# A transformer layer on eight cores: first query tile's causal mask as matmuls, first norm in halves, a new instruction order

## The chip, the cores and the metric

One Trainium2 chip, eight cores, one launch. Each core computes half of the query tokens of one of four sequences, on its own, with no exchange between cores. The metric is the device time of the slowest core in microseconds (us), median of several runs.

## What is computed

```python
x = x + layernorm(attention(layernorm(x)))     # x: 4 sequences, 1024 tokens, 256 features, fp32
x = x + layernorm(ffn(layernorm(x)))

def attention(x):                              # 16 heads of 16
    q = x @ W_DQ.T @ W_UQ.T                    # low-rank in form; W_DQ, W_UQ are 256 x 256
    ckv = x @ W_DKV.T                          # 64 features
    k, v = ckv @ W_UK.T, ckv @ W_UV.T
    scores = where(causal, q @ k.T / 4, -inf)
    return softmax(scores) @ v @ W_O.T + b_O

def ffn(x):                                    # two Hadamard transforms (fwht), signs and scales
    x = fwht(x * SU_ug) / 64
    x = silu(x @ W_gate.T * s_gate) * (x @ W_up.T * s_up)      # 1024 wide
    return fwht(x * SU_dp) / 64 @ W_down.T * s_dp
```

## The kernel before

**Tiles.** A core holds all 1024 keys of its sequence as four key tiles of 256 (each two token tiles of 128) and its own 512 queries as four query tiles of 128. Its queries are every second token, so query tile `qt` sees the first `2*(qt+1)` blocks of 128 keys; the last two of them lie on the diagonal and need the mask. The first query tile has only those two.

**Stages.** Per key tile: load x, first layer norm (`ln1 sums` on DVE, `ln1 root` on POOL, then `ln1 norm` on DVE for tile 0 and `ln1 apply` on ACT for the others), transposes on PE (`xt`) and a copy by ACT (`xt copy`), then the projections `q`, `ckv`, `k`, `v`. `q` uses the product of the two query weights, which PE computes once (`wq`, line 1278). Queries and keys are cut into three bf16 parts (`hi` and `cast` on ACT, `mid` on DVE, `low` on POOL), and DMAs issued by SP stack strips of these parts into `q_stack` and `k_stack` (`strips`, line 857): six strips for a tile's queries, six for its keys. Per query tile: `sa` computes scores row-wise (lines 1367 and 1370, masks by line 1374), DVE reduces them to row maxima (`row`, line 1146), PE transposes the maxima (`mt`, line 1381), they are cut into three parts and loaded into further rows of `q_stack` (`max load`). Then `st` computes the transposed scores less the maxima (line 1393), ACT takes the exponential (`exp`, line 1059), POOL masks diagonal blocks (`clip`, lines 904 and 906: a clamp to finite values and a product with a 0/1 mask, each 128 x 256), PE multiplies with the values (`pv`, line 1410). After the output projection `wo` and two norms comes the FFN of that tile: `x2t`, `had`, `gu` (line 1449), `dn` (line 1461).

**The weights of the FFN's down projection** are Hadamard-transformed on the chip: twelve `mix` steps on POOL (line 936: three stages of four), one matmul stage `wd` (line 1287), scaling on ACT and POOL. A stage of `mix` opens when the stage before is done.

**Order.** Each engine runs a program written out beforehand by a list scheduler in the file (`Plan`). An operation may be picked once everything that it needs has been placed. Among the operations of an engine that can start within `SLACK[engine]` ns of the earliest, the one with the lowest due time is picked. Due times come from constants: `WINDOWS` for the streams of PE, with the steps that follow an operation of PE on other engines (`hi`, `cast`, `low`, `strips`, `clip`) taking its due time; `MIX_FROM` and `MIX_STEP` for the `mix` steps (`MIX_FROM + MIX_STEP * i`, where `i` counts `signs`, `signed` and then the twelve steps); `D_FROM`, `LATER_FROM` and `LATER_STEP` for loads that are not needed early; `EARLY` is the order of the first twelve loads on SP. `took` holds the cost that the scheduler assumes for an operation. `CAPS` limits how many of the eight PSUM banks one kind of result may hold. On the chip each engine then runs its list strictly in order, waiting on semaphores. `WARM_UP` names operations of PE that have matmuls of zeros, 512 columns each, put in front of them (line 1272).

**One detail of the first norm.** For a key tile, DVE takes the statistics of both token tiles, aggregates them, adds epsilon; then POOL takes one root for both; then DVE normalises both. PE's first transpose waits for the first normalised token tile.

## Time and profile before

| | us |
|---|---|
| runs of the kernel | 155.46, 157.29, 157.78 |
| median | 157.29 |
| the profiled execution, its time | 157.22 |
| its span on the slowest core (core 7) | 155.4 |
| spans of cores 0 to 6 | 152.4, 152.2, 152.4, 151.6, 152.6, 152.2, 151.3 |

| engine, core 7 | busy us | share of the span |
|---|---|---|
| PE (TensorE matmul) | 143.3 | 92% |
| PEld (TensorE weight load) | 114.2 | 73% |
| DVE (VectorE) | 95.1 | 61% |
| ACT (ScalarE) | 75.6 | 49% |
| POOL (GpSimd) | 83.6 | 54% |

Rows of a timeline give the start and the length in us, then engine, line, operation, output<-input, shape and the number of instructions merged; in brackets the idle time of the engine before it and what ended it. Rows of groups end with busy time in us, the mean of one instruction in ns, and the idle time before them with its releasers. SPq is the queue of SyncE, which issues the DMAs. A busy PE is modelled: matmuls are pipelined.

### The profile page before, as it was taken

Reading aid. Unit: us, or ns where it says so; the run is one execution under the profiler, and the core shown is the slowest. Engines: PE = TensorE matmul, PEld = TensorE weight load, DVE = VectorE, ACT = ScalarE, POOL = GpSimd, SP = SyncE. Lnnn points to the kernel's source line nnn. Section 1 sums busy time; section 2 is a strip of 40 time slices with the busy share of each in tenths; the row PEclk is TensorE's granted clock in tenths of the full one; section 3 lists DMA queues with packets and bytes.
Section 4 is the critical chain, followed back from the end, with each engine's and each line's share of the span. In section 5 each row is a group of like instructions: output and inputs, shape, how many; then the busy total and the mean of one; then the engine's idle time right before and its main releaser. Section 6 shows DMA issues by size and latency. Waiting matters only on the chain.

```text
span 155.4 us, 4623 instructions; the slowest of 8 cores (151.3 to 155.4 us)
## 1 busy us (share of the span) xinstructions
PE 143.3 (92%) x1827; PEld 114.2 (73%) x1827; DVE 95.1 (61%) x235; ACT 75.6 (49%) x196; POOL 83.6 (54%) x156
## 2 busy tenths in 40 slices
PE   6799599939999999999999999999999999999980
PEld 2366367637654775699789777999999999899960
DVE  1462115839879979977799999766002137843353
ACT  3018935440684774624891671429989502202200
POOL 1236799999399597997863533305566603210011
PEclk9999999996999999999999999999999999999998
DMA  3776985454341699602100000000000000010000
GB/s 100 212 237 160 234 197 137 114 151 122 95 58 17 166 314 343 128 17 72 37 4 2 4 4 0 0 5 4 4 0 4 4 4 0 0 67 0 4 34 34
DMA packets 12825, 12.01 MB, mean 77 GB/s; under 512 B 1758, under 2 KB 10878, under 8 KB 12798
## 3 DMA queue, kind: packets, MB, share of 16 engines
q1 hardware_dynamic: 12804, 11.72, 28.3%
q8 instruction: 15, 0.25, 0.7%
q14 instruction: 6, 0.05, 0.1%
HBM read 6.16 MB, written 0.52 MB: 43 GB/s over the span
## 4 chain that ended last, share of the span: by engine, by line
PE 80%; ACT 6%; DVE 4%; DMA 4%; issue 3%; POOL 1%; POOLq 0%; DVEq 0%
PE psum_X L1449 19%; PE psum_X L1393 11%; PE psum_X L1410 11%; PE psum_X L1367 10%; PE psum_X L1461 7%; PE psum_X L1374 3%; PE psum_X L1435 2%; PE psum_X L1420 2%; PE psum_X L1272 2%; PE psum_X L1336 2%; PE psum_X L1320 2%; DMA xk<-x_keys 2%; PE psum_X L1308 2%; PE psum_X L1287 2%; PE psum_X L1278 2%
## 5 line engine op out<-in xcount | busy, mean ns | idle before, releaser
L1146 DVE TENSOR_REDUCE row_max<-psum_X 128x1 f32<-128x512 f32 (+3 forms) x76 | 45.2, 652 | 5.0 <-PE psum_X L1374 4.7
L1059 ACT ACTIVATE probs<-psum_X 128x512 f32<-128x512 f32 x80 | 37.7, 590 | 13.5 <-PE psum_X L1393 12.4
L1449 PE MATMUL psum_X<-hx,wug 128*128 128x128 f32 x256 | 31.7, 278 | 0.0
L1449 PEld LDWEIGHTS psum_X<-hx,wug 128*128 128x128 f32 x256 | 30.1, 192 | 0.9 <-issue 0.4
L906 POOL TENSOR_TENSOR probs<-probs,keep 128x256 f32<-128x256 f32 x32 | 23.3, 729 | 2.7
L1367 PE MATMUL psum_X<-k_stack,q_stack 96*64 96x512 bf16 (+1 forms) x160 | 21.8, 353 | 2.6 <-DMA q_stack<-q_parts 2.6
L904 POOL TENSOR_SCALAR probs<-probs 128x256 f32<-128x256 f32 x32 | 12.9, 402 | 18.0 <-ACT probs L1059 17.9
L1393 PE MATMUL psum_X<-q_stack,k_stack 99*128 99x128 bf16 (+1 forms) x320 | 20.0, 214 | 0.2 <-ACT probs L1059 0.2
L1393 PEld LDWEIGHTS psum_X<-q_stack,k_stack 99*128 99x128 bf16 x320 | 17.3, 98 | 3.6 <-issue 2.2
L1410 PE MATMUL psum_X<-probs,v_ones 128*32 128x128 f32 (+1 forms) x640 | 19.1, 264 | 0.0
L1410 PEld LDWEIGHTS psum_X<-probs,v_ones 128*32 128x32 f32 x640 | 15.9, 110 | 3.5 <-issue 2.0
L1086 ACT ACTIVATE tanh_g<-psum_X,ffn_constants 128x128 f32<-128x128 f32 x32 | 9.1, 369 | 17.6 <-PE psum_X L1449 17.6
L1367 PEld LDWEIGHTS psum_X<-k_stack,q_stack 96*64 96x64 bf16 x160 | 9.2, 113 | 8.9 <-issue 4.8
L1461 PE MATMUL psum_X<-wd,hT 128*128 128x256 f32 x64 | 14.7, 380 | 0.0
L1461 PEld LDWEIGHTS psum_X<-wd,hT 128*128 128x128 f32 x64 | 11.8, 190 | 1.4
L1374 PE MATMUL psum_X<-masks,ident 128*64 128x128 bf16 (+2 forms) x88 | 12.1, 257 | 0.0
L1272 PE MATMUL psum_X<-zeros 128*128 128x512 bf16 x31 | 11.0, 478 | 1.2 <-DVE zeros L1093 1.2
L1225 DVE SCALAR_TENSOR_TENSOR tanh_g<-tanh_g,psum_X 128x512 f32<-128x512 f32 x8 | 5.5, 684 | 10.6 <-ACT tanh_g L1086 10.6
L882 POOL TENSOR_TENSOR rstd_lnf<-var_eps_lnf,minus_half 128x1 f32<-128x1 f32 x4 | 2.2, 547 | 17.6 <-DVE var_eps_lnf L1110 17.6
L1176 DVE STREAM_TRANSPOSE xk<-psum_X 128x128 f32<-128x128 f32 x16 | 5.0, 311 | 10.0 <-PE psum_X L1410 10.0
L913 POOL TENSOR_TENSOR xk<-xk,rden 128x64 f32<-128x64 f32 x16 | 4.5, 291 | 7.2 <-DVE rden L1179 7.2
L882 POOL TENSOR_TENSOR rstd_lna<-var_eps_lna,minus_half 128x1 f32<-128x1 f32 x4 | 2.2, 559 | 9.4 <-DVE var_eps_lna L1110 9.4
(99 smaller groups left out, 196.8 us busy)
## 6 DMA issues: line engine op xcount, KB each, us to landing
k_stack<-k_parts SPq DMA_DIRECT2D x24, 128.0 KB, 2.8
q_stack<-q_parts SPq DMA_DIRECT2D x24, 64.0 KB, 2.4
xk<-x_keys SPq DMA_DIRECT2D x4, 256.0 KB, 6.7
wd<-w_down_t SPq DMA_DIRECT2D x2, 512.0 KB, 6.7
wug<-w_gate_t SPq DMA_DIRECT2D x2, 512.0 KB, 8.3
wug<-w_up_t SPq DMA_DIRECT2D x2, 512.0 KB, 9.4
probs<-w_q SPq DMA_DIRECT2D x1, 512.0 KB, 6.5
xr<-x_own SPq DMA_DIRECT2D x2, 256.0 KB, 8.6
```

Source lines behind the costliest of these rows:

```text
L904: nc.gpsimd.tensor_scalar(diagonal, diagonal, FINITE, 0.0, ALU.min, ALU.max).then_inc(clipped, 1)
L906: nc.gpsimd.tensor_tensor(diagonal, diagonal, keep[:].unsqueeze(1).broadcast_to((P, QUAD, G)), ALU.mult).then_inc(clipped, 1)
L1059: nc.scalar.activation(probs[:, slot, h:h + heads, first:WIDTH], scores, ACT.Exp, scale=DH ** -0.5)\
L1086: last = nc.scalar.activation(tanh_g[:, n % 2, cols], psum[bank][:, cols], ACT.Tanh, scale=scales_ug[:, JT + jt:JT + jt + 1])
L1146: nc.vector.tensor_reduce(of[:, columns], src[:, 0:pairs * keys].rearrange("p (i n) -> p i n", i=pairs), AX_X, ALU.max).then_inc(psum_take ...
L1272: nc.tensor.matmul(dst[:], zeros[:, 0:P], zeros[:], start=True, stop=True)
L1367: last = nc.tensor.matmul(to[:, 0:CK * whole].rearrange("p (a n) -> p a n", a=whole), queries, k_stack[0:KS, a:a + whole, at], start=(i == ...
L1374: last = nc.tensor.matmul(diagonal, ident16[:, G * h:G * (h + 1)], mask.unsqueeze(1).broadcast_to((P, pairs, P)), start=False, stop=True, ...
L1393: last = nc.tensor.matmul(dst[:, width * i:width * (i + 1)], k_stack[0:KM, kt // TK, at, P * (kt % TK):P * (kt % TK + 1)], q_stack[0:KM, q ...
L1410: last = nc.tensor.matmul(psum[bank][32 * h:32 * (h + 1), first:WIDTH], v_ones[:, kt, col:col + 32], probs[:, slot, h, first:WIDTH], start ...
L1449: last = nc.tensor.matmul(psum[bank][:, WIDTH * jj:WIDTH * (jj + 1)], wug[:, c, j0:j0 + P], hx[:, qt, c], start=(c == 0), stop=(c == DT - 1))
L1461: last = nc.tensor.matmul(psum[bank][:, 0:D], hT[:, qt % HIDDEN_SLOTS, jt], wd[:, jt, :], start=(jt == 0), stop=(jt == JT - 1))
```

## The change

It does five things. `CLIPPED_FROM = 1`: for the first query tile, each group of four heads' transposed scores gets one more matmul, an identity times the transposed mask repeated for the four heads (256 columns, accumulated onto the scores), and the two POOL instructions of `clip` go; the other three query tiles keep `clip`. The first key tile's norm runs token tile by token tile: sums, root and normalisation each in two halves. The fourth key tile's `ln1 apply` is placed only after the second one's `xt copy`. Two costs in `took` rise (`ln1 apply` 560 to 1010, `cast` 290 to 350). And the constants that set the order are others: windows, slacks, bank limits, the order of the early loads, and the warm-up matmuls (31 in all before, 37 after).

```diff
@@ -49,6 +49,7 @@
 EPS = 1e-5
 MASKED = -3.0e38
 FINITE = 3.0e38
+CLIPPED_FROM = 1
 
 F32 = mybir.dt.float32
 BF16 = mybir.dt.bfloat16
@@ -78,32 +79,32 @@
 
 
 WINDOWS = {
-    "project": [(-2716.3, -7090.4), (-4755.5, -5249.6), (-2039.4, -4227.4), (770.5, 2447.9)],
-    "values": [(4114.1, 7404.9), (849.2, 1882.0), (3346.6, -2175.7), (-11329.3, -11286.3)],
-    "maxima": [(-2127.0, -4553.6), (-395.1, -4784.5), (-1874.1, -555.9), (-73.4, 797.2)],
-    "scores": [(-2436.5, -4409.8), (-2119.3, -2154.1), (491.1, 1522.9), (501.7, -1173.9)],
-    "context": [(-3948.9, 2114.9), (-1796.6, 5687.2), (-11156.0, 1610.0), (-664.4, -1717.4)],
-    "ffn": [(3746.0, 7282.6), (1213.6, 3744.3), (545.0, 5518.8), (-2083.0, -11067.4)],
+    "project": [(-7001.5, -10663.2), (-6537.8, -6563.3), (-4310.7, -6228.5), (-1769.1, 102.0)],
+    "values": [(-1214.5, 10299.3), (872.6, 6684.9), (614.3, -6784.6), (-13656.3, -15971.6)],
+    "maxima": [(-5629.2, -6882.5), (-2767.9, -3817.2), (-654.9, -2337.5), (-1096.4, 1484.0)],
+    "scores": [(-932.0, -3531.9), (-1587.1, -2186.4), (-547.0, 1998.1), (1411.4, -4541.6)],
+    "context": [(-3327.4, -110.4), (-1470.7, 3584.2), (-8751.0, -2926.6), (-595.8, -5285.6)],
+    "ffn": [(1404.7, 14918.1), (4169.7, -594.1), (224.5, 2029.8), (-2267.4, -7321.7)],
 }
-FOLD_FROM, FOLD_STEP = 1815.3, 140.1
-MIX_FROM, MIX_STEP, LATER_FROM, D_FROM = -405.1, -248.2, -212.4, -468.8
-EARLY = [("x load", 0), ("id load",), ("uq load",), ("x load", 1), ("x load", 2), ("wdkv load",), ("mask load",), ("x load", 3), ("uv load",), ("kv load",), ("ones load",), ("h load",)]
-LATER_STEP = 22.1
-IDENT_FROM = 394.2
-STAY = 947.8
-SLACK = {"PE": 23.0, "ACT": 186.0, "DVE": 111.0, "Pool": 272.0, "SP": 1670911.0, "FFN": 1000000000.0}
+FOLD_FROM, FOLD_STEP = 1259.2, 446.4
+MIX_FROM, MIX_STEP, LATER_FROM, D_FROM = -1954.2, -1006.1, -1616.7, -1881.0
+EARLY = [("x load", 0), ("id load",), ("uq load",), ("x load", 1), ("wdkv load",), ("x load", 3), ("x load", 2), ("kv load",), ("h load",), ("ones load",), ("uv load",), ("mask load",)]
+LATER_STEP = 166.2
+IDENT_FROM = 666.4
+STAY = 1925.3
+SLACK = {"PE": 75.0, "ACT": 118.0, "DVE": 124.0, "Pool": 1823379.0, "SP": 774.0, "FFN": 1000000000.0}
 
 
 TAIL = {"PE": 205.0, "ACT": 140.0, "DVE": 125.0, "Pool": 95.0, "SP": 100.0}
 SWITCH = 95.0
 PERIOD, BUSY = 3413.0, (0.76, 0.44)
 
-WARM_UP = {("xt", 0): 9, ("xt", 1): 5, ("xt", 2): 2, ("ckv", 0): 2, ("q", 1, 0): 5, ("wq",): 3, ("v", 0, 0): 2, ("v", 1, 0): 1, ("v", 2, 0): 1, ("v", 3, 0): 1}
+WARM_UP = {("xt", 0): 16, ("xt", 1): 2, ("xt", 2): 6, ("ckv", 2): 4, ("ckv", 3): 1, ("q", 1, 0): 2, ("v", 1, 0): 5, ("v", 2, 0): 1}
 
 ROWS = {"sa": 0.72, "st": 0.76, "k": 0.5, "v": 0.5}
 TILES = {"pv": "128x32", "sa": "128x64", "ckv": "128x64", "k": "64x128", "v": "64x128"}
 
-CAPS = {"sa": 4, "st": 4, "gu": 7, "pv": 3}
+CAPS = {"sa": 3, "st": 3, "gu": 3, "pv": 6}
 
 NOT_BEFORE = ("mix", "signs", "signed", "w load", "g load", "s load", "s spread", "o load", "xr load", "d load", "more ones load")
 
@@ -237,7 +238,7 @@
         return pairs_joined(op[4]) * op[4] / 0.96 + 66
     if kind == "st":
         w, heads = WIDTH - first_query(op[1], op[3]), heads_shared(op[1], op[3])
-        return heads * w / 2.4 + 4 * heads
+        return heads * (w + G * (op[1] < CLIPPED_FROM)) / 2.4 + 4 * heads
     if kind == "exp":
         return heads_shared(op[1], op[3]) * (WIDTH - first_query(op[1], op[3])) / 1.2 + 54
     if kind == "pv":
@@ -260,7 +261,7 @@
         "wq": 1730, "wd": 880,
         "xt copy": 480, "hi": 278, "ckv copy": 180, "v copy": 282,
         "wq copy": 800, "wd scale": 850, "max hi": 160, "max cast": 510, "signed": 1140,
-        "ln1 sums": 1050, "ln1 norm": 650, "ln1 apply": 560, "mid": 350, "cast": 290, "join": 128, "max rest": 200,
+        "ln1 sums": 1050, "ln1 norm": 650, "ln1 apply": 1010, "mid": 350, "cast": 350, "join": 128, "max rest": 200,
         "gate": 610, "up": 610, "dn sums": 770, "dn centre": 540, "add": 420,
         "mix": 1220, "signs": 1440, "share": 330, "keep": 250, "clip": 1250, "ident": 250, "low": 630, "max low": 310, "ln1 root": 600, "lna root": 600, "lna shift": 800,
         "lnx root": 600, "lnf root": 600, "wd fold": 1360,
@@ -349,7 +350,7 @@
     if kind in ("ln1 root", "ln1 norm"):
         return [({"ln1 root": "ln1 sums", "ln1 norm": "ln1 root"}[kind],) + rest]
     if kind == "ln1 apply":
-        return [("ln1 root", a)]
+        return [("ln1 root", a)] + [("xt copy", a - 2)] * (a > 2)
     if kind == "xt":
         return [("ln1 apply" if a else "ln1 norm", a), ("id load",)]
     if kind == "xt copy":
@@ -381,7 +382,7 @@
         return [("exp",) + rest + (0,), ("keep",)]
     if kind == "pv":
         kts = KEY_GROUPS[a][rest[2]]
-        return [("clip", a, rest[1], kt) for kt in kts if kt >= DIAGONAL[a]] + [("exp",) + rest[:2] + last_scores(a, kt) for kt in kts] + [("v copy",) + divmod(kt, TK) for kt in kts]
+        return [("clip", a, rest[1], kt) for kt in kts if a >= CLIPPED_FROM and kt >= DIAGONAL[a]] + [("exp",) + rest[:2] + last_scores(a, kt) for kt in kts] + [("v copy",) + divmod(kt, TK) for kt in kts]
     if kind == "turn":
         return [("pv",) + rest + (len(KEY_GROUPS[a]) - 1,)]
     if kind == "share":
@@ -445,7 +446,7 @@
     if kind == "mt":
         return [(step,) + rest for step in ("join", "max hi", "max rest", "max cast", "max low", "max load")]
     if kind == "st":
-        return [("exp",) + rest] + [("clip",) + rest[:3]] * (rest[2] >= DIAGONAL[rest[0]])
+        return [("exp",) + rest] + [("clip",) + rest[:3]] * (rest[0] >= CLIPPED_FROM and rest[2] >= DIAGONAL[rest[0]])
     if kind == "pv":
         if rest[2] < len(KEY_GROUPS[rest[0]]) - 1:
             return []
@@ -946,14 +947,17 @@
                     last.then_inc(dp_folded, 1)
                 if kind == "ln1 root":
                     a, = rest_
-                    pool.wait_ge(summed["ln1"], turn[("ln1 sums",) + rest_] + 1)
                     tiles = slice(TK * a, TK * (a + 1))
+                    if not a:
+                        for t in range(TK):
+                            pool.wait_ge(summed["ln1"], t + 1)
+                            root("ln1", slice(t, t + 1))
                     if a:
+                        pool.wait_ge(summed["ln1"], turn[("ln1 sums",) + rest_] + TK)
                         nc.gpsimd.tensor_scalar(minus_mean1[:, tiles], mv["ln1"][:, tiles, 0], -1.0, None, ALU.mult).then_inc(scaled_mean, 1)
-                    root("ln1", tiles)
-                    if a:
+                        root("ln1", tiles)
                         pool.wait_ge(scaled_mean, 2 * rooted_ln1 + 1)
-                        pool.wait_ge(rooted["ln1"], n + 1)
+                        pool.wait_ge(rooted["ln1"], n + TK)
                         nc.gpsimd.tensor_tensor(minus_mean1[:, tiles], minus_mean1[:, tiles], rstd["ln1"][:, tiles], ALU.mult)\
                           .then_inc(scaled_mean, 1)
                         rooted_ln1 += 1
@@ -1119,16 +1123,17 @@
                 if kind == "ln1 sums":
                     a, = rest_
                     dve.wait_ge(xk_loaded[a], 16)
-                    tiles = range(TK * a, TK * (a + 1))
-                    for t in tiles:
-                        last = moments("ln1", t, xk[:, t, :])
-                    done = step_done(last)
-                    dve.wait_ge(dve_done, done)
-                    aggregate("ln1", slice(TK * a, TK * (a + 1)))
+                    groups = [range(TK * a, TK * (a + 1))] if a else [range(t, t + 1) for t in range(TK)]
+                    for tiles in groups:
+                        for t in tiles:
+                            last = moments("ln1", t, xk[:, t, :])
+                        done = step_done(last)
+                        dve.wait_ge(dve_done, done)
+                        aggregate("ln1", slice(tiles.start, tiles.stop))
                 if kind == "ln1 norm":
                     a, = rest_
-                    dve.wait_ge(rooted["ln1"], turn[("ln1 root",) + rest_] + 1)
-                    for t in range(TK * a, TK * (a + 1)):
+                    for t in range(TK):
+                        dve.wait_ge(rooted["ln1"], t + 1)
                         nc.vector.tensor_scalar(xk[:, t, :], xk[:, t, :], mv["ln1"][:, t, 0:1], rstd["ln1"][:, t:t + 1],
                                                 ALU.subtract, ALU.mult).then_inc(xn_ready[a], 1)
                 if kind == "mid":
@@ -1386,12 +1391,16 @@
                         pe.wait_ge(max_loaded[qt], 16 * 2)
                         if qt % 2 == 0:
                             pe.wait_ge(ones_loaded[qt // 2], 16)
-                    first, heads = first_query(qt, kt), heads_shared(qt, kt)
+                    first, heads, masks = first_query(qt, kt), heads_shared(qt, kt), qt < CLIPPED_FROM
                     width = WIDTH - first
                     for i in range(heads):
                         at = QUAD * quad + h + i
                         last = nc.tensor.matmul(dst[:, width * i:width * (i + 1)], k_stack[0:KM, kt // TK, at, P * (kt % TK):P * (kt % TK + 1)],
-                                                q_stack[0:KM, qt, at, first:WIDTH], start=(i == 0), stop=True, skip_group_check=True)
+                                                q_stack[0:KM, qt, at, first:WIDTH], start=(i == 0), stop=not masks, skip_group_check=True)
+                    if masks:
+                        diagonal = dst[:, 0:heads * width].rearrange("p (h n) -> p h n", h=heads)[:, :, 0:G]
+                        last = nc.tensor.matmul(diagonal, ident16[:], mask_t.unsqueeze(1).broadcast_to((P, heads, G)),
+                                                start=False, stop=True, skip_group_check=True)
                     last.then_inc(psum_filled[bank], 1)
                 if kind == "pv":
 
@@ -1401,7 +1410,7 @@
                         if quad == 0 and kt >= DIAGONAL[qt]:
                             wait_taken(pe, "v", *divmod(kt, TK))
                         wait_taken(pe, "st", qt, quad, *last_scores(qt, kt))
-                        if kt >= DIAGONAL[qt]:
+                        if qt >= CLIPPED_FROM and kt >= DIAGONAL[qt]:
                             pe.wait_ge(clipped, 2 * (turn["clip", qt, quad, kt] + 1))
                     for kt in KEY_GROUPS[qt][j]:
                         slot, first = probs_slot(qt, quad, kt)[0], first_query(qt, kt)
```

## Rows read from the trace of the kernel before

**Rows 1.** Table by stretch, core 7: busy PE, PEld, DVE, ACT, POOL; clock; DMA

```profile
0.00:34.00 34.00, 26.83 (x191) 17.13 (x193) 13.60 (x41) 16.77 (x46) 22.19 (x42) 1.00 0.65 172
34.00:38.00 4.00, 4.00 (x60) 3.51 (x54) 3.80 (x8) 0.28 (x1) 4.00 (x4) 0.57 0.48 129
...
60.00:148.00 88.00, 88.00 (x1259) 77.35 (x1252) 55.68 (x135) 43.41 (x112) 40.32 (x79) 1.00 0.09 24
```

**Rows 2.** Spans and mean granted clocks of three cores

```profile
core 0: 152.4 us, clock 0.999
...
core 5: 152.2 us, clock 0.994
...
core 7: 155.4 us, clock 0.984
```

**Rows 3.** Timeline of PE: two rows of core 7, two of core 5

```profile
29.48 0.66 PE L1298 MATMUL psum_X<-first_weights,xk 128*128 128x128 f32 x4
...
44.63 0.27 PE L1381 MATMUL psum_X<-first_weights,row_max_thrice 128*48 128x128 f32 x1
...
29.45 0.66 PE L1298 MATMUL psum_X<-first_weights,xk 128*128 128x128 f32 x4
...
41.47 0.27 PE L1381 MATMUL psum_X<-first_weights,row_max_thrice 128*48 128x128 f32 x1
```

**Rows 4.** List of waits of core 7 (total, times, longest), PE's longest

```profile
PE psum_X L1367 <- DMA q_stack<-q_parts: 2.6, 1, 2.6
```

**Rows 5.** SP, core 7: a wait; key strips issued 20 to 32 us

```profile
SPq L857 <- ACT q_parts L1019: 1.9, 1, 1.9
...
L857 SPq DMA_DIRECT2D k_stack<-k_parts x7: 582/586/2797, 23.6 to 31.5; - x7
```

**Rows 6.** Core 7: chain that ended last, group of warm-up loads, timeline

```profile
26.26 0.11 PE psum_X L1374 x2
...
L1272 PEld LDWEIGHTS psum_X<-zeros 128*128 128x128 bf16 x31 | 3.3, 116 | 5.2 <-issue 2.9 <-DVE zeros L1093 1.2
...
41.99 0.97 PE L1393 MATMUL psum_X<-q_stack,k_stack 99*128 99x64 bf16 x20
```

**Rows 7.** Groups by line, core 7; then the idle before L1410, 40 to 56

```profile
L1146 DVE TENSOR_REDUCE row_max<-psum_X 128x1 f32<-128x512 f32 (+3 forms) x76 | 45.2, 652 | 5.0 <-PE psum_X L1374 4.7 <-PE psum_X L1367 0.2
...
L906 POOL TENSOR_TENSOR probs<-probs,keep 128x256 f32<-128x256 f32 x32 | 23.3, 729 | 2.7
...
L904 POOL TENSOR_SCALAR probs<-probs 128x256 f32<-128x256 f32 x32 | 12.9, 402 | 18.0 <-ACT probs L1059 17.9
...
  issue: 1.5, 3
```

**Rows 8.** Timeline of PE: three rows of core 7, two of core 0

```profile
1.18 4.02 PE L1272 MATMUL psum_X<-zeros 128*128 128x512 bf16 x9 [1.18 <-DVE zeros L1093]
...
6.30 1.09 PE L1298 MATMUL psum_X<-first_weights,xk 128*128 128x128 f32 x4 [1.10 <-DVE xk L1132]
...
8.46 2.96 PE L1278 MATMUL psum_X<-probs 128*128 128x256 f32 x8
...
8.26 1.99 PE L1278 MATMUL psum_X<-probs 128*128 128x256 f32 x8 [0.85 <-DMA probs<-w_q]
...
40.40 0.27 PE L1381 MATMUL psum_X<-first_weights,row_max_thrice 128*48 128x128 f32 x1
```

**Rows 9.** Timeline of core 7, an apply on ACT and a wait of PE

```profile
16.02 1.09 ACT L1027 ACTIVATE xk<-xk,minus_mean,rstd_ln 128x256 f32<-128x256 f32 x2
...
18.62 0.66 PE L1308 MATMUL psum_X<-xT,first_weights 128*64 128x128 f32 x8 [1.60 <-ACT xT L1014]
```

**Rows 10.** Query strips, core 7, issued 36 to 48 us, then 48 to 60

```profile
DMA to landing us min/median/max: 2.0/2.0/2.1
...
DMA to landing us min/median/max: 7.0/7.4/8.4
```

**Rows 11.** Timeline of core 7, three Hadamard steps on POOL

```profile
19.44 3.72 POOL L936 TENSOR_TENSOR hT<-wd 128x512 f32<-128x512 f32 x3 [0.59 <-DMA wd<-w_down_t]
```

## Prediction

> **What bounds the kernel now.** I read the table by stretch first. PE is busy for 88.00 of the 88.00 us between 60 and 148, but only for 26.83 of the first 34.00; from 34 to 38 it is busy throughout, at a granted clock of 0.57 [rows 1]. So PE sets the end, and an idle or slow PE is found only early. What a new order can give is there; what the change adds to PE's work is paid in full.
>
> Then the list of cores: core 7 spans 155.4 us, core 0 152.4 and core 5 152.2 [rows 2]; no other is above 152.6. The profiled execution took 157.2, core 7's span and 1.8 around it. The timed runs are 155.46, 157.29 and 157.78: their median, 157.29, is this case of one late core, and 155.46 looks like an execution without it. I make the sum against 157.2.
>
> Where core 7 loses its 3 us is found beside core 5. Both start the transposes of the fourth key tile within 0.03 us (29.48, 29.45); the transpose of the second query tile's maxima is at 44.63 on core 7, at 41.47 on core 5 [rows 3]. That is (44.63 - 29.48) - (41.47 - 29.45) = 3.1 us. PE's list of waits says what lies between: 2.6 us on the query strips of that tile [rows 4], after which the clock stands at the lower level, 1.2 GHz, for much of 34 to 38 [rows 1]. Those strips are late at their issuer. SP waits 1.9 us for the first tile's queries and from then on issues strip after strip at 0.586 us each; but one issue of the second tile's keys took 2.797, a stall of 2.2 [rows 5].
>
> **The change part by part.**
>
> *The mask of the first query tile on PE.* Added: 4 quads by 2 key tiles, 8 matmuls of 128 rows and 4*64 = 256 columns in bf16, one behind each group of four scores. The trace has no such matmul; the nearest is the mask of the row maxima, whose two halves of 256 columns take 0.11 us together in the chain [rows 6]. 8*0.11 = 0.9 us. From the other side: if each also paid for its own load of 128 columns, 0.116 as for a warm-up [rows 6], it is 8*0.226 = 1.8. I take 0.9, as the score matmuls around them show hidden loads: 20 of them, each with its own load, took 0.97 us, 0.05 each, less than one load alone [rows 6]. The Trainium skill ("TensorE: Matmul & The Clock Gate", section "The mechanism") says that a weight load overlaps running matmuls only where it goes to another row group; all of these use all the rows, so by that rule the term would be the 1.8. The trace does not follow it: 20 loads of 0.116 would be 2.3 us, and 20 matmuls with them took 0.97 [rows 6].
>
> Removed: 8 clips, 16 instructions on POOL, 8*(0.402 + 0.729) = 9.0 us [rows 7], all between 41 and 50 us. POOL is not the bound; this is worth only what PE waits for it. In front of the products (line 1410) PE's loads idle 1.5 us in three places between 40 and 56 [rows 7], part of it a change of tile mode. So the gain is 0 to 1.5; I take 0.5, one place of the three.
>
> *The first norm in halves, 16 warm-up matmuls in front of its transposes.* PE now idles 1.10 us for the first normalised token tile [rows 8]; halves can give no more than that, and less, as PE will not be free: 9 warm-ups take 4.02 us from 1.18, so 16 at that pace end at 8.3, unless the clock rises on the way. The product of the two query weights comes next. On core 0, where PE was ready in time, it starts at 8.26 on its DMA [rows 8], so that it will start between 8.26 and about 9.4 (8.3 and transposes of 1.09) instead of 8.46. With the clock up by then it takes 1.99 as on core 0, not 2.96 [rows 8]. Its end then moves between 1.2 us earlier and nothing. What that is worth at the end: core 0 is 1.07 us ahead of core 5 at the second transpose of maxima (40.40, 41.47) and yet ends at 152.4 against 152.2 [rows 2, 3, 8]. A lead there is used up in waits for what comes later. I take 0 by itself and count it with the strips.
>
> *A new order, with two costs of ACT raised (apply 560 to 1010, cast 290 to 350) and the fourth tile's apply put behind the second tile's copy.* The trace bears out the first: the two instructions of an apply take 1.09 [rows 9]. Today the fourth tile's apply runs at 16.02, in front of the copy for which PE idles 1.60 [rows 9]. Moving it gives the second tile's queries, keys and strips up to 1.1 us, and an earlier weight product starts the strips sooner by part of the 1.9 that SP waits. SP's slack falls from unlimited to 774 ns, so it no longer sits on a late strip while another is ready. Behind a strip on SP stand all later strips and the loads of the maxima, and the row maxima of the next tile wait for those; nothing else of PE's work is ready by then, so the lateness shows. On every core the gain is between 0 and 1.9; as a lead is mostly lost later, I take 0.8. On core 7 it does more. No order repairs the stall of an issue, but its cost is not linear: core 5 passes the same place with a mean clock of 0.994, core 7 with 0.984 after its 2.6 us of idle [rows 2, 4]. A strip chain earlier by a microsecond, or any other work put there for PE, keeps the clock, and what is left of the wait is lost again later as a lead is. So I take off the whole 3.1; the other end, nothing of it, is rival A.
>
> *The later order and the bank limits* (scores 4 to 3, row maxima 4 to 3, gate and up 7 to 3, products 3 to 6) rearrange work on a PE without idle from 60 to 148 us. I cost them at nothing; the cover is the FFN, which fills PE whenever attention is late. Without that cover, each reduction of the row maxima that PE had to sit out would cost up to DVE's 0.65 us [rows 7]; this stays a bound and no term.
>
> *Sum*: 157.2 - 3.1 - 0.8 + 0.9 - 0.5 = 153.7. With all ends low, 157.2 - 3.1 - 1.9 - 1.5 + 0.9 = 151.6; with all high, 157.2 - 3.1 + 1.8 = 155.9.
>
> **The rivals.**
>
> *A. One core still stops.* For it: the stall is in SP's issue itself, which stays, and two of the three timed runs were above 157. Against it: seven cores of eight passed without losing more than the others. Then 157.2 - 0.8 + 0.9 - 0.5 = 156.8, from 155.3 (the full 1.5 and 1.3 of the strips' gain) to 159.0 (157.2 + 1.8).
>
> *B. Weight loads slip in front of strips: slower.* With SP's slack at 774 ns, an output or FFN weight load goes out whenever no strip is due at once. Price: strips land in 2.0 us when alone and in 7.4 when issued behind the weights [rows 10]. The last strips of the second tile, 5.4 us later, hold PE that much longer: 157.2 + 5.4 + 0.9 - 0.5 = 163.0. It decides once the delay exceeds the 3.5 us that the sum gains. The Trainium skill ("DMA: Bandwidth & Descriptors", "Queues, rings and completion order") says that each DMA engine takes descriptors in ring order; by that rule strips wait for all bytes in front of them, and the trace agrees (7.4 against 2.0). Against it: the due times of the first three tiles' strips, -4.3 and lower (in thousands of the diff's constants), come before those of all such loads, -1.3 to -0.1, so it can happen only in gaps.
>
> *C. The Hadamard steps get in front of the low parts on POOL: slower.* Their due times now run from -4.0 down to -15.0, and those of the second tile's low parts are -6.5; before, it was -0.9 to -3.6 against -4.8 to -5.2. POOL's slack becomes unlimited, so it takes the lowest. Three steps take 3.72 us from 19.44 [rows 11]; all twelve, 14.9, would hold POOL until 34.3, and strips of low parts behind them could not land before 37, with an issue and 2.0 us of landing [rows 5, 10]. PE starts at 33.7 now; 3.3 us later is 157.2 + 3.3 + 0.9 - 0.5 = 160.9. It decides from some ten steps in front; fewer fit into what POOL has free. Against it: the last eight open only when the first four are done, and these wait for their weights until 19.44 [rows 11].
>
> **How the numbers follow.** The forecast, 153.7 (151.6 to 155.9), has 0.56; A 0.26; B 0.10; C 0.08. I call two per cent, 3.1 us, about what a measurement here can tell from no change: faster means below 154.1. Some seven tenths of the forecast's share lie there, 0.39; within: the other 0.17 and A, 0.43; slower: B and C, 0.18. The range, 151.6 to 159.0, takes in the forecast and A and leaves B and C out.
>
> **What would show it.** Right: no wait of PE on strips beyond 1 us and no clock below 0.9 after 12 us on any core; the second transpose of maxima before 41 on all; the weight product in about 2 us; 8 matmuls of 0.11 with the scores; POOL 9 us less busy; eight spans within 1.5 us. Wrong: strips of the second tile that land in over 4 us (B), Hadamard steps ahead of its low parts (C), or PE idle after 60 us, which would show that the FFN no longer covers the attention.

## The result and the profile after

The changed kernel takes 161.91 us (161.34 to 162.55), the kernel before beside it 157.38: a ratio of 1.037, 95% interval 1.031 to 1.043. It is slower, and outside the predicted range. The profiled execution took 161.34. Some executions are in a slower state (one die at a lower clock, or a time over 1.5% above the fastest); ratios and spans here leave them out, the medians of times do not.

Two rows of the changed kernel's page (core 4, its slowest), busy time by engine and the granted clock by slice:

```profile
PE 146.8 (92%) x1841; PEld 114.4 (72%) x1841; DVE 96.0 (60%) x236; ACT 76.3 (48%) x196; POOL 74.7 (47%) x141
...
PEclk9999999969999999999999999999999999999999
```

and two of its list of cores:

```profile
core 1: 155.4 us, clock 1.000
...
core 7: 158.4 us, clock 0.989
```

POOL is 8.9 us less busy than on core 7 before, as worked out. But core 1, at the higher clock throughout, ends 3 us after the good cores of before [rows 2], and six cores end 1.7 us or more after core 1. The table by stretch of core 4 (same columns as [rows 1]):

```profile
30.00:40.00 10.00, 8.26 (x98) 5.77 (x98) 6.92 (x13) 2.59 (x8) 7.37 (x8) 0.83 0.41 94
...
50.00:60.00 10.00, 7.83 (x88) 4.45 (x86) 7.43 (x17) 6.48 (x15) 5.17 (x11) 1.00 0.61 163
60.00:148.00 88.00, 87.90 (x1299) 75.91 (x1298) 55.54 (x132) 43.79 (x110) 37.10 (x75) 1.00 0.10 27
```

PE still has next to no idle time from 60 to 148 (0.1 us). A mark inside that stretch splits the loss: PE's transposes of the first query tile's x2 (line 1426, after 1435). PE's timeline on core 1, first transposes and last products, of the kernel before:

```profile
60.38 0.44 PE L1426 MATMUL psum_X<-first_weights,late 128*128 128x128 f32 x2
...
144.78 2.97 PE L1461 MATMUL psum_X<-wd,hT 128*128 128x256 f32 x13
```

and of the changed kernel:

```profile
60.56 0.44 PE L1435 MATMUL psum_X<-first_weights,late 128*128 128x128 f32 x2
...
148.83 2.32 PE L1470 MATMUL psum_X<-wd,hT 128*128 128x256 f32 x10
```

From the mark to PE's end it is 147.75 - 60.38 = 87.4 us before and 151.15 - 60.56 = 90.6 after. That **tail** is the same on all eight cores to within 0.07 us in both profiles, so one profile measures it. The **front**, up to the mark, varies: 59.6 to 63.7 us with a median of 60.5 before, 60.6 to 64.7 with a median of 63.4 after. So the loss is 2.9 us in the front and 3.2 us in the tail; the median span went from 152.3 to 158.2. From one execution of the kernel before to the next the median of the eight spans scatters by 0.4 us (standard deviation of 28), so a front from one profile is no surer than that.

Up to 28 us PE idles less than before, 3.1 us in the middle of the cores where it was 4.5; from there to the mark it idles more, 4.2 where it was 1.9. It stops in three places there, not every core in each. Three lists of waits, of cores 7, 2 and 4:

```profile
PE psum_X L1372 <- issue: 2.6, 1, 2.6
...
PE psum_X L1372 <- DMA k_stack<-k_parts: 2.7, 1, 2.7
...
PE psum_X L1398 <- DVE row_max L1151: 1.6, 1, 1.6
```

The first is the old stop of [rows 4], at the second tile's row maxima: the list names no releaser, but on core 7 the last query strip of that tile lands at 32.16 and the row maxima begin at 32.25. Six cores now stop there 1.2 us or longer; before, the seven other cores lost 0.2 to 0.8. The second is at the third tile's row maxima. The third has its reason in DVE's queue on core 4:

```profile
55.38 0.48 DVE L1207 SCALAR_TENSOR_TENSOR xr<-attn,rstd_lna,xr 128x256 f32<-128x256 f32 x1 [2.37 <-DMA xr<-x_own]
```

DVE stands 2.37 us for the residual's load, and the row maxima queued behind it keep PE's banks. Timelines of core 7 of the changed kernel, POOL and then SP, and last a row of SP before:

```profile
22.14 3.72 POOL L937 TENSOR_TENSOR hT<-wd 128x512 f32<-128x512 f32 x3
25.93 4.94 POOL L937 TENSOR_TENSOR late<-hT 128x512 f32<-128x512 f32 x4
30.95 4.93 POOL L937 TENSOR_TENSOR hT<-late 128x512 f32<-128x512 f32 x4
35.84 0.66 POOL L967 TENSOR_TENSOR q_parts<-rest,q_parts 128x256 bf16<-128x256 f32 x1
...
42.23 0.67 POOL L967 TENSOR_TENSOR k_parts<-rest,k_parts 128x256 bf16<-128x256 f32 x1 [4.75 <-ACT k_parts L1026]
...
25.68 6.59 SPq L858 DMA_DIRECT2D q_stack<-q_parts  x9
...
43.01 1.84 SPq L858 DMA_DIRECT2D k_stack<-k_parts  x3
...
50.10 0.40 SPq L814 DMA_DIRECT2D xr<-x_own  x1
```

```profile
35.12 1.85 SPq L857 DMA_DIRECT2D k_stack<-k_parts  x3
```

Eleven Hadamard steps in a row now run ahead of the third tile's first low part (35.84). Its last one comes at 42.23; that one waits 4.75 us for ACT, and ACT for a `mid` on DVE that the new order puts behind the second tile's row maxima. So the last three of that tile's key strips are issued from 43.01, where it was 35.12, and the last one lands at 47.7 in the middle of the cores, where it was 37.1. The residual's load is issued behind the fourth tile's query strips, at 47.7 to 50.3; before, seven cores issued it at 45.3 to 46.6 (core 7 at 50.0), ahead of those strips, and DVE nowhere waited for it.

### The profile page after: what moved, and what is told of

The parts are those of the page before. It is cut to its first block, busy times and chain, and to the rows that moved or that the text cites. A ratio compares the mean times of both kernels' runs of the same rounds, so it can differ in the third digit from the quotient of the medians.

```text
span 159.6 us, 4629 instructions; the slowest of 8 cores (155.4 to 159.6 us)
## 1 busy us (share of the span) xinstructions
PE 146.8 (92%) x1841; PEld 114.4 (72%) x1841; DVE 96.0 (60%) x236; ACT 76.3 (48%) x196; POOL 74.7 (47%) x141
## 4 chain that ended last, share of the span: by engine, by line
PE 64%; DMA 9%; DVE 7%; SPq 5%; issue 5%; POOL 4%; ACT 4%; POOLq 0%; DVEq 0%
PE psum_X L1458 19%; PE psum_X L1419 10%; PE psum_X L1398 8%; PE psum_X L1372 7%; PE psum_X L1470 7%; DMA xk<-x_keys 4%; DMA xr<-x_own 3%; SPq L858 3%; DVE row_max L1151 3%; PE psum_X L1444 2%; PE psum_X L1379 2%; PE psum_X L1429 2%; DVE stats_ln L1106 1%; DMA q_stack<-q_parts 1%; ACT probs L1063 1%
## 5 line engine op out<-in xcount | busy, mean ns | idle before, releaser
L1458 PE MATMUL psum_X<-hx,wug 128*128 128x128 f32 x256 | 34.0, 281 | 0.0
L1458 PEld LDWEIGHTS psum_X<-hx,wug 128*128 128x128 f32 x256 | 30.6, 192 | 1.9 <-issue 1.7
L1398 PE MATMUL psum_X<-q_stack,k_stack 99*128 99x128 bf16 (+1 forms) x320 | 22.1, 214 | 1.6 <-DVE row_max L1151 1.6
L1398 PEld LDWEIGHTS psum_X<-q_stack,k_stack 99*128 99x128 bf16 x320 | 18.8, 98 | 6.0 <-issue 3.5
L907 POOL TENSOR_TENSOR probs<-probs,keep 128x256 f32<-128x256 f32 x24 | 17.4, 726 | 2.0
L905 POOL TENSOR_SCALAR probs<-probs 128x256 f32<-128x256 f32 x24 | 9.6, 401 | 17.0 <-ACT probs L1063 17.0
L1372 PEld LDWEIGHTS psum_X<-k_stack,q_stack 96*64 96x64 bf16 x160 | 8.5, 110 | 11.3 <-issue 6.8
L1277 PE MATMUL psum_X<-zeros 128*128 128x512 bf16 x37 | 11.6, 454 | 1.2 <-DVE zeros L1097 1.2
L1379 PE MATMUL psum_X<-masks,ident 128*64 128x128 bf16 (+2 forms) x88 | 11.3, 248 | 0.0
L1277 PEld LDWEIGHTS psum_X<-zeros 128*128 128x128 bf16 x37 | 3.7, 112 | 6.4 <-issue 3.4
```

What stands on the lines that cost most here:

```text
L905: nc.gpsimd.tensor_scalar(diagonal, diagonal, FINITE, 0.0, ALU.min, ALU.max).then_inc(clipped, 1)
L907: nc.gpsimd.tensor_tensor(diagonal, diagonal, keep[:].unsqueeze(1).broadcast_to((P, QUAD, G)), ALU.mult).then_inc(clipped, 1)
L1277: nc.tensor.matmul(dst[:], zeros[:, 0:P], zeros[:], start=True, stop=True)
L1372: last = nc.tensor.matmul(to[:, 0:CK * whole].rearrange("p (a n) -> p a n", a=whole), queries, k_stack[0:KS, a:a + whole, at], start=(i == ...
L1379: last = nc.tensor.matmul(diagonal, ident16[:, G * h:G * (h + 1)], mask.unsqueeze(1).broadcast_to((P, pairs, P)), start=False, stop=True, ...
L1398: last = nc.tensor.matmul(dst[:, width * i:width * (i + 1)], k_stack[0:KM, kt // TK, at, P * (kt % TK):P * (kt % TK + 1)], q_stack[0:KM, q ...
```

## The experiments

Except in run 8, the scheduler's order of every engine was held, and only the named edit made. Each ratio is to runs of the kernel before on the same chip. The span is the median over all cores of the compared executions (for the kernel before, of all its runs); front and tail are medians of eight cores of the profiled execution. A dash stands where there is no ratio, with one execution to compare.

| run | time, us | ratio to before | span | front | tail |
|---|---|---|---|---|---|
| before | 157.38 | | 152.6 | 60.5 | 87.4 |
| changed kernel | 161.91 | 1.037 [1.031, 1.043] | 158.2 | 63.4 | 90.6 |
| 1 masks, old order | 159.79 | 1.018 [1.009, 1.027] | 153.2 | 61.7 | 87.5 |
| 2 masks and norms, old order | 158.35 | 1.005 [0.998, 1.011] | 153.1 | 61.5 | 87.5 |
| 3 clips, new order | 168.32 | 1.075 [1.065, 1.084] | 164.5 | 69.1 | 90.6 |
| 4 residual first | 164.06 | 1.041 [1.028, 1.053] | 157.9 | 62.8 | 90.6 |
| 5 regrouped | 162.31 | - | 158.2 | 63.6 | 90.3 |
| 6 third keys early | 168.01 | 1.077 [1.069, 1.085] | 162.6 | 67.7 | 90.6 |
| 7 run 6, residual, values, regrouped | 168.32 | 1.074 [1.066, 1.082] | 164.5 | 69.8 | 90.3 |
| 8 old bank limits | 166.51 | - | 163.1 | 68.2 | 90.2 |
| 9 low parts between | 161.55 | 1.033 [1.022, 1.044] | 157.3 | 62.2 | 90.6 |
| 10 and residual, values | 160.54 | 1.024 [1.012, 1.035] | 156.4 | 61.1 | 90.6 |
| 11 warm-ups at the stop | 161.34 | 1.031 [1.020, 1.041] | 157.9 | 63.1 | 90.6 |
| 12 strips by ACT, old order | 161.95 | 1.032 [1.024, 1.041] | 157.5 | 66.3 | 87.4 |
| 13 strips by ACT, new order | 166.23 | - | 159.9 | 65.0 | 90.6 |
| 14 three more issues, old order | 160.33 | - | 156.3 | 64.5 | 87.4 |
| 15 three repairs | 159.13 | 1.024 [1.007, 1.042] | 154.9 | 60.4 | 90.3 |

**Code or order?** Run 1:

```diff
+        self.program["Pool"] = [op for op in self.program["Pool"] if op[0] != "clip" or op[1] >= CLIPPED_FROM]
...
+                    if masks:
...
+                        last = nc.tensor.matmul(diagonal, ident16[:], mask_t.unsqueeze(1).broadcast_to((P, heads, G)),
+                                                start=False, stop=True, skip_group_check=True)
```

> The kernel before with its order of every engine held exactly as it was; only the first query tile's masks move: 8 matmuls on PE, its 8 clips (16 POOL instructions) gone. Theory (the masks were mis-sized): each mask matmul costs with its change of weights 0.15 to 0.2 us and nothing comes back from POOL, so +1.2 to +1.7 us on every core, ratio 1.008 to 1.011, spans of the undisturbed cores near 153.8. Rival (the term as predicted): +0.9 for the matmuls, -0.5 for the products that no longer wait for POOL, +0.4 us, ratio about 1.003. If the masks alone were the loss, the ratio would be 1.03.

Run 2 adds the diff's `ln1 sums`, `ln1 root` and `ln1 norm`.

> As the run with the masks alone in the old order, and the first norm in halves as well: all of the new code, none of the new order (9 warm-up matmuls before the first transposes, as before). Theory: the halves are worth nothing at the end, so the time is that of the masks alone within 0.5 us, and what is missing up to the changed kernel, some 3 us, is the order's. Rival: the halves bring PE the 1.1 us for which it waited at the first token tile, time 1 us below the masks alone. Rival: more, smaller steps on DVE and POOL delay the first tile, time 0.5 us or more above.

Run 3 puts the clips back into the new order:

```diff
...
+                ops.insert(next(i for i, op in enumerate(ops) if self.when[op] >= then), ("clip", 0, quad, kt))
```

> The changed kernel with its order of every engine held exactly; only the first query tile's masks go back: no mask matmuls, the 8 clips on POOL, put where their exponentials end. Theory: 1.2 to 1.7 us faster than the changed kernel, so 160.3 and still slower than before by some 3 us (ratio 1.02). Rival: without the masks on PE the products at 42 to 46 us wait for POOL, and nothing is gained (161.5 or more). If the masks were all of the loss: 157.4.

In the old order the masks cost 0.6 us of median span, nearer to the predicted 0.4 than to my new theory; the interval of run 1's time allows more, but run 2, with the same masks, is 0.5% above before. On PE each mask takes 0.11 us from its start to the next start, 0.9 for the eight, as predicted. The norm halves show no gain there, to within the scatter. All code together leaves 5 of the 5.6 us of span to the order, in which I count the warm-ups and the early loads. Run 3 fell to its rival: in the new order the clips, put where the scheduler has the exponentials end, cost 6 us more than the masks on PE. Two waits of core 6, of four that make 5.2 us:

```profile
45.49 0.54 PE L1426 MATMUL psum_X<-probs,v_ones 128*32 128x128 f32 x16 [2.20 <-POOL probs L914]
...
47.84 0.87 PE L1426 MATMUL psum_X<-probs,v_ones 128*32 128x128 f32 x16 [1.81 <-POOL probs L914]
```

PE waits for the clips themselves (line 914 there): the new order puts the first products right behind the scores.

**The tail.** Run 5:

```diff
...
+        ops[first:first + 8 + len(scores)] = gates[:4] + scores[:6] + gates[4:] + scores[6:]
```

> The changed kernel with its order held, except on PE between 99 and 106 us: the same 8 gate/up pieces and 11 score pieces in two groups each instead of turn and turn about (10 changes of kind fewer; before, 42 changes lie between the first and the third x2 transposes, after 64). Read: the time from the first x2 transpose to PE's last instruction, which is 87.4 us on all cores of the kernel before and 90.6 on all cores of the changed one. Theory (a change of kind costs PE some 0.085 us that no wait shows): 89.7 to 90.0. Rival (the changes are free and the 3.2 us are only work that moved behind the transpose): 90.6. Rival (the turns cover the exponentials): longer than 90.6.

The start of the stretch in the changed kernel (timeline of PE, core 1), and of the same work in run 5:

```profile
100.20 0.66 PE L1458 MATMUL psum_X<-hx,wug 128*128 128x128 f32 x4
100.70 0.61 PE L1398 MATMUL psum_X<-q_stack,k_stack 99*128 99x128 bf16 x8
101.15 0.66 PE L1458 MATMUL psum_X<-hx,wug 128*128 128x128 f32 x4
101.65 0.51 PE L1398 MATMUL psum_X<-q_stack,k_stack 99*128 99x128 bf16 x8
```

```profile
101.30 2.00 PE L1462 MATMUL psum_X<-hx,wug 128*128 128x128 f32 x16
103.14 1.40 PE L1402 MATMUL psum_X<-q_stack,k_stack 99*128 99x128 bf16 x24
```

Four gate/up matmuls alone take 0.50 us from start to next start, sixteen together 1.84, 0.46 per four. The tail fell from 90.6 to 90.3: 0.27 us for 10 changes of kind, 0.03 each and not 0.085. The theory was right in kind and too dear for this pair. Other pairs cost more; the changed kernel, core 1, around the second transpose of maxima:

```profile
65.06 1.12 PE L1292 MATMUL psum_X<-hT,ffn_constants 128*128 128x512 f32 x2
66.02 0.27 PE L1386 MATMUL psum_X<-first_weights,row_max_thrice 128*48 128x128 f32 x1
...
70.14 0.41 PE L1372 MATMUL psum_X<-k_stack,q_stack 96*64 96x512 bf16 x2
70.47 0.71 PE L1458 MATMUL psum_X<-hx,wug 128*128 128x128 f32 x4
71.11 0.62 PE L1372 MATMUL psum_X<-k_stack,q_stack 96*64 96x512 bf16 x4
71.67 0.71 PE L1458 MATMUL psum_X<-hx,wug 128*128 128x128 f32 x4
```

Behind row maxima, whose output takes 64 columns of PE, the same four take 0.64 (70.47 to 71.11) and 0.55. From the mark to the third x2 transpose, adding starts to next starts by kind: gate/up 10 runs 15.1 us before, 18 runs 15.8 after; row maxima 8 runs 9.2, 12 runs 9.9; products 6 runs 7.2, 8 runs 7.4; scores 9 runs 8.2, 16 runs 8.9; and 0.96 for a folded weight (line 1292) that before lay in the front. Unrounded, the sum is 3.4; behind the third transpose it is 0.2 shorter, as a piece of scores (0.23 by the scheduler's figures) comes earlier. Of the 3.2 that remain, 1.3 is work that lay in the front before: that weight, and a piece of row maxima, 0.33 by the same figures. The other 1.9 go with 22 more changes of kind, at almost no idle time. Run 5 shows 0.03 each for changes between kinds that use the same tile of PE, and 12 of the 22 are such. The other 10 change the tile's columns; they are left with some 0.15 each, an estimate that no run tests. The rows agree in size: in the tail a mask of row maxima is followed after 0.05 us by more row maxima and after 0.15 by another kind. The diff shows the price beside the change: `SWITCH = 95.0`, the ns that the scheduler itself charges when PE's tile changes.

Run 8 is the exception: the scheduler made a new order from the old limits.

```diff
-CAPS = {"sa": 3, "st": 3, "gu": 3, "pv": 6}
+CAPS = {"sa": 4, "st": 4, "gu": 7, "pv": 3}
```

> The changed kernel planned with the old bank limits (scores and row maxima 4, gate and up 7, products 3). The limits on gate/up and products never bind, so only those on scores and row maxima differ; the planned order then has 111 changes of kind on PE instead of 141, 56 instead of 64 between the first and third x2 transposes. Theory (changes of kind cost): first x2 transpose to the end shorter than 90.6 by what 0.085 us each makes, unless PE then waits for the row maxima on DVE, which the waits would show. Rival (the limits cost nothing either way): within 0.3 us of 90.6.

It is slower, with 3.8 us of waits on key strips on core 7; its tail, 90.2 with 1.0 or more of idle time, holds other work (three folded weights for one) and can't be compared. The limits on gate/up and products bind nowhere: changing them alone leaves the scheduler's order as it is.

**The front.** Run 4:

```diff
...
+        self.program["SP"].insert(self.program["SP"].index(("strips", 0, 3, 0)), ("xr load", 0))
```

> The changed kernel with its order held exactly, except that SP issues the first load of the residual (xr) ahead of the fourth tile's strips, some 10 us earlier. Theory (DVE stands still for it): the 2.4 us in which DVE waits at the residual's addition vanish and with them PE's 1.6 us for the row maxima behind it on the latest core; 1.0 to 2.0 us faster than the changed kernel, about 160. Rival (the end is set elsewhere): PE loses the same time at another wait, time within 0.5 us of the changed kernel. A load in front of the strips could also delay them: then PE's stop at the second tile's row maxima is no shorter and the third tile's comes later.

By itself it gains nothing that the span shows (0.3 us, within the scatter). Run 6 moved the third tile's second key half ahead:

```diff
+        for engine, op, other in (("DVE", ("mid", "k", 2, 1), ("row", 1, 2, 0, 384, 0)), ("ACT", ("cast", "k", 2, 1), ("v copy", 2, 1)),
...
+            self.program[engine].insert(self.program[engine].index(other), op)
```

> The changed kernel with its order held, except that the second half of the third tile's keys is split at its old place (ahead of the second tile's row maxima on DVE, of the exponentials on ACT, behind the low parts before it on POOL), and the third tile's strips go out ahead of the scale, bias and output weight transfers. Theory: the third tile's strips arrive some 3 us earlier, PE's waits of 1.8 to 2.7 us for them (cores 2, 3, 6) vanish, the first x2 transpose comes at 62 instead of 63.4 us in the middle of the cores, the median span falls from 158.2 to about 157, the time from 161.9 to about 160.7. Rival (PE has to wait for SP at one place or another): spans unchanged within 0.4 us.

It lost 4 us: the split needs a buffer that POOL's low part gives back, POOL is in its Hadamard steps until 35.8, and ACT's copies of the values stood behind the cast; PE waited for them up to 6.8 us. (Run 7, with this edit and three more, had the same stall, up to 8.9 us, and missed its 158 to 159 by 9 us; it tells nothing else.) That pointed to POOL, and run 9 moves its low parts too, with the steps that follow them:

```diff
+        for engine, op, other in (("Pool", ("low", "q", 2, 0), ("mix", 1, 0, 1)), ("Pool", ("low", "k", 2, 0), ("mix", 1, 0, 1)),
+                                  ("DVE", ("mid", "k", 2, 1), ("row", 1, 2, 0, 384, 0)), ("ACT", ("cast", "k", 2, 1), ("hi", "q", 3, 0)),
+                                  ("Pool", ("low", "k", 2, 1), ("mix", 2, 1, 1)), ("SP", ("strips", 0, 2, 2), ("s spread",)),
...
```

> The changed kernel with its order held, except that POOL makes the third tile's three low parts between the Hadamard steps as before (after the sixth and the eighth step, not after all twelve), the second half of that tile's keys is split ahead of the second tile's row maxima on DVE and right behind the values' copies on ACT, and SP issues the third tile's strips ahead of scale, bias and output weight. Theory (in the new order the Hadamard steps hold the third tile's low parts until 35.8 us, and with them the split of its second key half, its last strips and PE's third tile of row maxima): the waits of 1.8 to 2.7 us on key strips (cores 2, 3, 6) go, the first x2 transpose comes 1 us earlier in the middle of the cores (62.4 for 63.4), median span about 157.2. Rival (that chain is hidden, the stops are SP's): median span 158.2 within 0.4. Rival (the low parts in between delay the folded weights instead): a wait of PE on them at 44 to 48 us, no gain.

The third tile's last key strip lands at 41.5, the wait on key strips is gone, and the front is 1.2 us shorter (the span 0.8). Now all eight cores have the next stop, of 1.1 to 1.6 us, as DVE waits 2.3 to 3.4 us for the residual's load; here core 1:

```profile
PE psum_X L1404 <- DVE row_max L1157: 1.6, 1, 1.6
```

Run 10 adds the residual's load and moves the fourth tile's context product and values ahead of the stop; run 15 keeps the first, leaves out the second and regroups as in run 5.

```diff
...
+        self.program["SP"].insert(self.program["SP"].index(("strips", 0, 3, 0)), ("xr load", 0))
...
+        for op in (("ckv", 3), ("v", 3, 0), one):
+            ops.remove(op)
+            ops.insert(ops.index(("sa", 1, 2, 0, 384, 0)), op)
```

> As the run with the low parts between the Hadamard steps, and the residual's load ahead of the fourth tile's strips, and the fourth tile's context product and values ahead of the second tile's row maxima. Theory (PE's stops before 63 us are these three places): first x2 transpose at 61.0 to 61.5 in the middle of the cores, median span 155.5 to 156, time near 158; what is left to the kernel before is then the 3.2 us behind that transpose. Rival: each repair only moves the stop to the next strip that SP has not issued; first x2 transpose at 62.5 or later.

> The changed kernel with three repairs of its order: low parts between the Hadamard steps (with the third tile's keys and strips early), the residual's load ahead of the fourth tile's strips, scores and gate/up pieces regrouped. Theory: first x2 transpose near 61.0 in the middle of the cores as in the run that also moved the context product and the values (the residual, not these, made its gain over the low parts alone), 90.3 us from there to PE's end, median span 155.7, 3 above before: 2.9 behind the transpose and the rest the masks. Rival (the moved values made that gain): transpose at 62.2, span 156.9.

With run 15 the front is 60.4 us, as before the change and with the masks in it, and the tail is 2.9 longer: by the mark, what is left of the loss is the tail alone. The spans leave 2.3 us. That front is rid of the 1.3 us of work that now lie behind the mark, and it still has stops of about 1 us. The residual made the gain; the moved values cost 0.7. Two stops in a row had hidden each other: the residual's is worth 0.3 us of span alone and 1.8 of front behind run 9.

Two runs on the stop at the second tile's row maxima. Run 11:

```diff
+        WARM_UP["sa", 1, 2, 0, 384, 0] = 8
```

> The changed kernel with its order held and 8 more warm-up matmuls (1.7 us at the higher clock) just ahead of the second tile's row maxima, where PE stops for the strips by 1.3 to 3.3 us. Theory (the stop costs twice, by itself and by the lower clock after it): from the first row maxima of the second tile to their transpose takes 10.6 us on every core instead of up to 11.9; cores that stopped long end 1 us earlier, the median span falls by 0.5 to 1.0. Rival (the warm-ups come on top, since the strips land before they end): median span up by 0.3 to 1.0.

From those row maxima to their transpose it is 10.6 us on all eight cores, where it was up to 11.9, so the low clock behind the stop cost 1.3 us; but front and span are only 0.3 shorter. The third tile's key strips come no sooner (47.3 for 47.7), and PE stops for them on seven cores, 1.1 to 2.3 us. Runs 12 and 14, both in the old order:

```diff
...
+                    if a in ON_ACT and dt == (name == "k"):
+                        act.wait_ge(part_ready[0], n + 1)
+                        issue_strips(nc.scalar, WHICH.index(name), a, 0)
```

> The kernel before with its order held; the six strips of the second tile's high parts (three of queries, three of keys) are issued by ACT, where the high parts are made, instead of SP. Theory (from 13 us SP issues one strip of 0.6 us after another, and that sets when the second tile's row maxima can begin, whatever PE has done by then): SP is free of 6 x 0.62 = 3.7 us, the second tile's row maxima begin before 30 us where PE is ready, instead of at 30.5 to 31.9; the stops and the latest core's lag shrink, time 1 us or so below before. Rival (ACT pays the same 0.6 us for each issue and its casts come later): row maxima no earlier, time as before or above. Rival (the issue cost is one resource that all queues share): no change on SP's pace.

```diff
...
+                if op == ("strips", 0, 0, 2):
+                    for i in range(3):
+                        sp.dma_start(spare[:, i], q_parts[:, 0, 0]).then_inc(spare_filled, 16)
```

> The kernel before with its order held and three more strip copies (the first tile's query strip into a buffer that nobody reads) issued by SP behind the first tile's strips, at 20 us. Theory (SP's issues set when the second tile's row maxima begin): 3 x 0.62 = 1.9 us more ahead of them, so they begin at 32.5 to 33.5 instead of 30.5 to 31.9 on every core and the first x2 transpose comes 1.5 to 1.9 us later, near 62.2 instead of 60.45 in the middle of the cores. Rival (SP has slack there): row maxima and transpose where they were.

A row of SP's queue in run 14 (core 2), PE's longest wait there (core 0), and a row of ACT's queue in run 12 (core 3):

```profile
23.12 3.05 SPq L862 DMA_DIRECT2D spare<-q_parts  x3
```

```profile
PE psum_X L1373 <- DMA q_stack<-q_parts: 4.2, 1, 4.2
```

```profile
21.45 1.90 ACTq L806 DMA_DIRECT2D q_stack<-q_parts  x3
```

Three more issues, 1.8 to 1.9 us on five cores and up to 3.3, move the row maxima from 31.2 to 34.2 us in the middle of the cores and the mark from 60.5 to 64.5. So SP has no slack there; that the move is larger than the issues is not explained. Run 12 fell to its rival: ACT pays 0.63 us an issue too, and its copy of the next tile's transposes comes 3 us later. Run 13, the same edit in the new order, missed as well: the second tile's row maxima begin at 33.7 instead of 31.2. No version beat the kernel before.

## Why the prediction was wrong

*What bounds it*: right. PE idles 0.1 us between 60 and 148, and what lies there is paid in full.

*Later order at nothing*: **this step failed**, 3.2 us on every core. I took "no idle" for "no cost" and priced only idling. An order can also move work into the saturated stretch (1.3) and cut it into shorter runs (1.9, by count; run 5 shows 0.3 of it). The scheduler's own `SWITCH` stood in the diff, and I gave it no term. The Trainium skill ("TensorEngine Tiling (Array Packing)", section "Key Properties") says that a change of tiling mode drains the engine. The rows agree as far as they go: four gate/up matmuls take 0.55 to 0.64 behind the 64-column row maxima and 0.50 behind scores.

*Front and strips, -0.8*: **failed**; 2.9 us were lost. PE did get the second tile's transposes and the keys earlier, and the weight product took 1.99 us on every core, as predicted; but the row maxima begin at 31.2 us in the middle of the cores as before: SP's issues set that, and an earlier PE only stops longer. The rest is mainly two new stops, the third tile's key strips and the residual's load, both from the order (runs 9 and 15).

*Core 7's stop, -3.1 taken off whole*: **failed**. The stop is no accident of one core but the end of a chain without slack, and the change, which left the chain as it was, made it common. The low clock came with it: 0.83 in the mean of 30 to 40 us on core 4. The second transpose of maxima, forecast before 41 us on all cores, came at 41.1 to 44.4, and the spans lie 4.2 us apart, not 1.5.

*Masks*: +0.4 predicted, +0.6 measured in the old order, the same within the scatter. POOL's relief, 0.5, was counted too low for the new order, which loses 6 us without it (run 3).

*Norm halves*: 0 predicted, none measured in the old order.

*Rivals*: the likeliest after the forecast was A, one core that stops; six did. C had the mechanism and named the wrong tile. Its objection, that the last eight Hadamard steps open late, let the second tile's low parts through and left the third's behind eleven steps; run 9 prices that, with the split and the issues behind it, at 0.8 to 1.2 us. Of B, the second tile's strips still land in 1.9 to 3.4 us; what was late was not a transfer behind weights but an issue behind strips, and the load that suffered was the residual's.

By terms, against the median core: front +2.9, masks included, and tail +3.2 make 6.1, where the median spans of the two profiled executions differ by 5.9. The slowest core was 3.1 above the median before and is 1.3 above it now, as the others fell back to it: 157.2 + 5.9 - 1.8 = 161.3, and the profiled execution took 161.34.

## What to carry to other kernels

Where an engine is saturated, cost a new order by the work it moves into that stretch and by its changes of kind, not by idle time alone; a mark that splits the program at the start of the stretch measures their sum in one profile. Before counting an engine's earlier readiness as a gain, find the queue that sets what it needs next, here SP's issues. Of several stops in a row, repair them together: each alone can show nothing.

## What the runs showed of the hardware

Issuing a strip took SP 0.6 us in the median and ACT 0.63, and the three extra ones of run 14 0.6 each on five cores: the price is of the issue, on either queue. Single issues took up to 2.8 us (core 7 before). The Trainium skill ("Perfetto Trace Analysis", section "What "DMA-bound" means") says that a solid row of DMA slices on the issuing engine is descriptor generation and not data; the trace agrees, as the second tile's strips, which took 0.6 us to issue, landed 1.9 to 3.4 us after it began.

A change of kind on PE costs 0.03 us between scores and gate/up, both 128 columns wide (run 5), and some 0.1 to 0.2 behind row maxima (four gate/up matmuls in 0.55 to 0.64 us against 0.46). From the mark on, eight cores agree to 0.07 us before and after the change, while their fronts differ by 4 us; in other runs the tails differ by up to 0.4 (run 15).
